# A mixture of experts on 15 slots: seven of them cut from two blocks of rows to one

**Profile.** How to read it: one execution, slowest core, us unless ns; L and a number is a source line. 1 busy time by engine, 2 the same in 40 slices (tenths; PEclk the granted TensorE clock), 3 DMA queues, 4 the chain that set the end, 5 groups by cost and what they waited for, 6 DMA issues and landing times. The chain is left out here.

```text
span 1068.8 us, 15315 instructions
## 1 busy us (share of the span) xinstructions
PE 958.6 (90%) x5718; PEld 620.8 (58%) x5718; DVE 662.3 (62%) x1021; ACT 538.6 (50%) x982; POOL 149.0 (14%) x126
## 2 busy tenths in 40 slices
PE   8999999999998747599999995899799989998997
PEld 4555544333333333499999982555478655544686
DVE  5667789888886254376777635555473387745733
ACT  3455446777778602388887824243252323333521
POOL 9100300020000106502111213000020300000200
PEclk9999999999999968699999997799899989989899
DMA  8434304010210017467676530030000370200001
GB/s 277 144 124 121 74 33 140 21 52 21 92 31 21 1 40 272 112 234 238 211 235 208 185 104 0 1 119 2 1 1 1 79 158 1 106 14 0 1 1 40
DMA packets 72020, 93.89 MB, mean 88 GB/s; under 512 B 20483, under 2 KB 49419, under 8 KB 71659
## 3 DMA queue, kind: packets, MB, share of 16 engines
q1 hardware_dynamic: 68587, 86.87, 26.5%
q0 software_dynamic: 2720, 6.04, 1.6%
q10 hardware_dynamic: 640, 0.00, 0.0%
HBM read 65.88 MB, written 17.33 MB: 78 GB/s over the span
## 5 line engine op out<-in xcount | busy, mean ns | idle before, releaser
L1104 DVE TENSOR_REDUCE negmax<-a_bank 128x2 f32<-128x1024 f32 (+2 forms) x240 | 260.9, 1114 | 44.0 <-PE a_bank L750 23.5
L1519 ACT ACTIVATE probs<-b_bank 128x512 f32<-128x512 f32 (+1 forms) x302 | 163.4, 589 | 128.0 <-PE b_bank L781 68.3
L792 PE MATMUL b_bank<-arena_r 64*128 64x512 f32 (+3 forms) x384 | 85.4, 443 | 17.9 <-ACT probs L1519 11.6
L820 PE MATMUL o_bank<-probs,vx 128*32 128x512 f32 (+3 forms) x548 | 100.4, 577 | 1.1 <-ACT probs L1519 1.1
L892 PE MATMUL b_bank<-parts_r,arena_r 128*128 128x256 f32 x720 | 89.1, 283 | 2.3 <-ACT probs L1577 2.3
L904 PE MATMUL a_bank<-arena_r 128*128 128x256 f32 x720 | 89.7, 285 | 0.0
L892 PEld LDWEIGHTS b_bank<-parts_r,arena_r 128*128 128x128 f32 x720 | 87.2, 191 | 2.7 <-ACT probs L1577 2.7
L904 PEld LDWEIGHTS a_bank<-arena_r 128*128 128x128 f32 x720 | 87.2, 192 | 0.0
L792 PEld LDWEIGHTS b_bank<-arena_r 64*128 64x128 f32 x384 | 37.6, 185 | 84.6 <-ACT probs L1519 49.8
L738 PE MATMUL a_bank<-arena_r 64*128 64x512 f32 (+3 forms) x384 | 81.8, 435 | 3.7 <-DVE negmax L1104 1.9
L1308 DVE TENSOR_TENSOR arena_r<-arena,arena_r 128x2048 fp32r<-128x2048 f32 x30 | 67.6, 2289 | 16.2 <-ACT arena_r L1568 16.2
(11 more groups left out here) (207 smaller groups left out, 1524.2 us busy)
## 6 DMA issues: line engine op xcount, KB each, us to landing
arena<-in_L_xattn_e_w SPq DMA_DIRECT2D x30, 1024.0 KB, 5.5
arena_r<-parts_r SPq DMA_DIRECT2D x42, 256.0 KB
arena_r<-scratch_kr SPq DMA_DIRECT2D x24, 256.0 KB, 10.2
scratch_kr<-parts_r SPq DMA_DIRECT2D x8, 512.0 KB
sent<-in_ctx SPq DMA_DIRECT2D x15, 256.0 KB, 3.3
oT<-sent SPq DMA_DIRECT2D x15, 256.0 KB, 5.2
arena_r<-scratch_k SPq DMA_DIRECT2D x12, 256.0 KB, 5.0
arena<-in_ctx SPq DMA_DIRECT2D x2, 1024.0 KB, 7.7
```

The lines of the kernel that those rows point to most:

```text
L792: mm = pe.matmul(banks[e][:, i * w:(i + 1) * w], k, q, start=True, stop=not a.causal, skip_group_check=i > 0)
L820: mm = pe.matmul(o_bank[at:at + w, q0:S], v_head(a, v_tile(a, b, kt), g * a.G + j), p, start=(kt == 0), stop=(kt == a.KT - 1), tile_positi ...
L1104: dve.tensor_reduce(negmax[:, gi % 2, half, qt, j:j + a.per_job], scores, AX.X, ALU.max, negate=True).then_inc(*a_free.next(step))
L1519: act.activation(prob_bufs[n % ring][:, 0:w], b_slot(key)[:, 0:w], ACT.Exp, scale=a.scale)\
```

**Starting point.**

- time, median of 3 runs (lowest to highest): 1068.32 us (1066.97 to 1071.98)
- time of the profiled execution: 1070.55 us
- its span in the trace: 1068.8 us
- TensorE busy, share of the span: 958.6 us, 90%
- VectorE, ScalarE, GpSimd busy: 662.3, 538.6, 149.0 us
- expert stage: first hidden matmul, end of the last output matmul: 444.96, 626.3 us
- in the stretch 525 to 550 us: PE, DVE, ACT, POOL busy: 25.00, 18.23, 19.73, 4.28 us
- the same stretch: DMA share, rate, TensorE's granted clock: 0.68, 222 GB/s, 1.00
- stretch 430 to 438 us: PE busy, DMA share: 0.90 us, 1.03
- stretch 438 to 445 us: PE busy, DMA share: 1.86 us, 0.12
- ScalarE's cast of one weight tile (128x2048): 1.90 us
- GpSimd's cast of one such tile, elsewhere in the kernel: 1.90 us
- GpSimd's issue of one indirect DMA: 0.96 to 1.05 us

**Task.**

```python
B, S, D, FF, E, K = 2, 512, 256, 1024, 8, 2
def _moe(x, rw, rb, w1, b1, w2, b2):
    xf = x.reshape(T, D)
    router_weights = softmax(xf @ rw + rb)
    topw, topi = top_k(router_weights, K)
    topw = softmax(topw)
    combine = zeros((T, E)).at[arange(T)[:, None], topi].add(topw)
    h = gelu(einsum('td,edf->etf', xf, w1) + b1[:, None, :], approximate=False)
    eo = einsum('etf,efd->etd', h, w2) + b2[:, None, :]
    return einsum('etd,te->td', eo, combine).reshape(x.shape)
x = _layernorm(x + _attn(x, x, x, ...))          # self-attention, causal, 16 heads
x = _layernorm(x + _attn(x, ctx, ctx, ...))      # cross-attention, 1024 keys
x = _layernorm(x + _moe(x, ...))
# second layer: self-attention, SwiGLU, cross-attention, SwiGLU, 4 heads
```

**Patch.** The 15 slots become eight of two blocks and seven of one (23 blocks instead of 30). The first full pairs of blocks of each expert go to large slots, what is left over to small ones; small work that finds no small slot takes a large one. The slots are worked in the order L, L, S, L, S, ..., L, S. VectorE's table work finds the places before the slots' experts (before, it was the other way round). The high part of the second weights is written by GpSimd instead of ScalarE. The scatter of row numbers comes after the loads of slots 0 and 1, and the slots' reads of them come one slot later.

```diff
-SLOT = 256
-SLOTS = (TOP * T + E * (SLOT - 1)) // SLOT
-ST = SLOT // P
+BLOCKS = (TOP * T + E * (P - 1)) // P
+LARGE = TOP * T // (2 * P)
+SMALL = BLOCKS - 2 * LARGE
+SLOTS = LARGE + SMALL
+ROWS = BLOCKS * P
+CASES = T // (2 * P)
+SLOT_NO = (0,) + tuple(n for i in range(SMALL) for n in (i + 1, LARGE + i))
+def blocks_of(s):
+    return 2 if SLOT_NO[s] < LARGE else 1
+def first_block(s):
+    return 2 * SLOT_NO[s] if SLOT_NO[s] < LARGE else LARGE + SLOT_NO[s]
...
 # TensorE
                 def slot_hidden(s):
...
-                            mm = pe.matmul(bank[:, 0:SLOT], w[m][:, c, f * P:(f + 1) * P],
-                                           slot_x(s % 2, n)[:, c, :], start=(i == 0), stop=(i == 3 * DC - 1))
+                            mm = pe.matmul(bank[:, 0:blocks_of(s) * P], w[m][:, c, f * P:(f + 1) * P],
+                                           slot_x(s, n)[:, c, :], start=(i == 0), stop=(i == 3 * DC - 1))
                 def slot_result(s):
...
-                    for t in range(ST):
+                    for t in range(blocks_of(s)):
...
 # VectorE: the table of places
-                need = ends[:, 0, 4:4 + E]
-                link(dve.tensor_scalar(need, rank[:, NT, :], 0.0, None, ALU.is_gt))
...
+                link(dve.tensor_tensor(above[:, :, :, :], count, case_no[:, :, :].unsqueeze(2).to_broadcast([P, 2, E, CASES]),
+                                       ALU.is_gt))
+                link(dve.tensor_reduce(ends[:, 0, :, 4:4 + E], above[:, :, :, :], AX.X, ALU.add))
...
+                dve.tensor_copy(place_no[:, :, :], placed[:, :, :]).then_inc(*vec.next("places"))
...
                 dve.tensor_copy(slot_e[:, :], slot_ef[:, :]).then_inc(*vec.next("slot_e"))
...
-                dve.tensor_copy(place_no[:, :, :], placed[:, :, :]).then_inc(*vec.next("places"))
...
                 def low_w(kind, s):
-                    dve.wait_ge(*act_done.when((kind, s)))
+                    dve.wait_ge(*(act_done if kind == "w1" else pool_done).when((kind, s)))
...
 # ScalarE
-                high_w("w1", 0)
+                high_w(0)
                 high_x(0)
                 high_x(1)
-                high_w("w1", 1)
+                high_w(1)
                 gelus(0)
-                high_w("w2", 0)
                 for s in range(SLOTS):
                     if s + 1 < SLOTS:
                         gelus(s + 1)
                     if s + 2 < SLOTS:
                         high_x(s + 2)
-                        high_w("w1", s + 2)
-                    if s + 1 < SLOTS:
-                        high_w("w2", s + 1)
+                        high_w(s + 2)
...
 # GpSimd, behind the scatter of the rows
+                def high_w2(s):
+                    if s >= 2:
+                        pool.wait_ge(*a_full.when(("eo", s - 2)))
+                    pool.wait_ge(*w2_load[s % 2].when(s))
+                    pool.tensor_copy(w2_part(s % 2, 0), w2_part(s % 2)).then_inc(*pool_done.next(("w2", s)))
+
+                high_w2(0)
+                for s in range(2):
+                    pool.wait_ge(*slot_in[s].when(s))
                 for t in range(NT):
+                    if t == TB:
+                        high_w2(1)
                     for k in range(TOP):
                         pool.indirect_dma_start(ids, IndirectOffsetOnAxis(ap=place_no[:, k, t:t + 1], axis=0),
                                                 token_id[:, k, t:t + 1], None).then_inc(*ids_out.next("all", 16))
                 for s in range(SLOTS):
                     pool.wait_ge(*ids_in[s % 2].when(s))
                     pool.wait_ge(*a_free.when(("eo", s)))
-                    for t in range(ST):
...
+                    for t in range(blocks_of(s)):
...
+                    if s + 2 < SLOTS:
+                        high_w2(s + 2)
...
 # SyncE's queue
                 for s in range(1, SLOTS):
                     if s + 1 < SLOTS:
                         slot_tokens(s + 1) if s + 1 >= 2 else None
                         first_weights(s + 1)
                     second_weights(s)
-                    if s == 1:
+                    if s == 2:
                         sp.wait_ge(*ids_out.when("all"))
-                    slot_ids(s - 1)
+                    if s >= 2:
+                        slot_ids(s - 2)
+                slot_ids(SLOTS - 2)
                 slot_ids(SLOTS - 1)
```

More of the change, by code:

```diff
@@ L30, with rows_of @@
 TOP = 2
-SLOT = 256
-SLOTS = (TOP * T + E * (SLOT - 1)) // SLOT
-ST = SLOT // P
+BLOCKS = (TOP * T + E * (P - 1)) // P
[9 more added lines that the diff above has]
+    return 2 * SLOT_NO[s] if SLOT_NO[s] < LARGE else LARGE + SLOT_NO[s]
+def rows_of(s):
+    return slice(first_block(s) * P, (first_block(s) + blocks_of(s)) * P)
 class Signal:
@@ L240, in first_layer @@
               ("sa0", B - 1, 3, TB - 1, 1, SA0_UNITS - 1): [("stack", "ca0", "k", u, c) for u in (2, 3) for c in range(DC)]}
-    fills = {("pv", "ca0", t // 8, t // 2 % 4, t % 2 * 4): ("fill", t) for t in range(SLOTS)}
+    fills = {("pv", "ca0", t // 8, t // 2 % 4, t % 2 * 4): ("fill", t) for t in range(-(-ROWS // (2 * P)))}
     each, steps = {kind: iter(of) for kind, of in kinds.items()}, []
@@ L390, in program @@
         slot_no = sb("slot_no", [1, SLOTS])
+        case_no = sb("case_no", [P, 2, CASES])
         slot_ef = sb("slot_ef", [1, SLOTS])
         slot_e = sb("slot_e", [1, SLOTS], U32)
[L394 removed]
+        no_token = lg[0:ROWS // (NT * E), :, :].rearrange("p t e -> p (t e)").bitcast(U32)
         def table(n, *shape, at=[0]):
@@ L410, in program @@
         rank = table((NT + 1) * E, NT + 1, E)
-        ends = table(4 * (4 + E), 4, 4 + E)
+        above = table(2 * E * CASES, 2, E, CASES)
+        ends = table(8 * (4 + E), 4, 2, 4 + E)
+        pair_row = table(4 + E, 4 + E)
+        base = table(1, 1)
+        single_row = table(E, E)
+        moved = table(E, E)
+        end_of = table(2 * E, 2 * E)[0:1]
+        wrapped = table(SMALL, SMALL)[0:1]
         place = table(NT * E, NT, E)
-        past = table(SLOTS * E, SLOTS, E)[0:1]
+        past = table(SLOTS * 2 * E, SLOTS, 2 * E)[0:1]
         token_id = table(TOP * NT, TOP, NT).bitcast(U32)
-        slot_id = table(SLOTS * ST, SLOTS, ST).bitcast(U32)
+        slot_id = table(BLOCKS, BLOCKS).bitcast(U32)
         b2 = table(D, D)[0:E]
@@ L435, in w2_part, with slot_hid, slot_x, slot_in_rows @@
             return room[:, at + 2048 * i:at + 2048 * (i + 1)]
[L437 to L444, removed]
+        def slot_hid(s, part):
+            at = 16384 + 4096 * (s % 2) + 2048 * part
+            return arena_r[:, at:at + 2048].rearrange("p (c t) -> p c t", c=FC)[:, :, 0:blocks_of(s) * P]
+        def slot_x(s, part):
+            return parts_r[:, s % 2, part, 0:DC * blocks_of(s) * P].rearrange("p (c t) -> p c t", c=DC)
         slot_gelu = probs[:, :, :].rearrange("p i t -> p (i t)").rearrange("p (c t) -> p c t", c=FC)
-        xS = [oT[:, i, :].rearrange("p (t d) -> p t d", t=ST) for i in range(2)]
-        yS = [x[:, :].rearrange("p (t d) -> p t d", t=ST) for x in (sums, rest)]
+        def slot_in_rows(s):
+            return oT[:, s % 2, 0:blocks_of(s) * D].rearrange("p (t d) -> p t d", d=D)
+        def slot_out_rows(s):
+            return (sums, rest)[s % 2][:, 0:blocks_of(s) * D].rearrange("p (t d) -> p t d", d=D)
         back = arena_f[:, 8192:8192 + TOP * NT * D].rearrange("p (k t d) -> p k t d", k=TOP, t=NT)
@@ L503, in v_head @@
             return vx[:, tile * 272 + h * 17:tile * 272 + h * 17 + 32]
-        sent = nc.dram_tensor("sent", (SLOTS * SLOT, D), F32, kind="Internal").ap()
-        returned = nc.dram_tensor("returned", (TOP * T + SLOTS * SLOT, D), F32, kind="Internal").ap()
-        ids = nc.dram_tensor("ids", (SLOTS * SLOT, 1), U32, kind="Internal").ap()
+        sent = nc.dram_tensor("sent", (ROWS, D), F32, kind="Internal").ap()
+        returned = nc.dram_tensor("returned", (TOP * T + ROWS, D), F32, kind="Internal").ap()
+        ids = nc.dram_tensor("ids", (ROWS, 1), U32, kind="Internal").ap()
         def bias_columns_of(att, which="kq"):
@@ L557, in program @@
         filled = signal("filled")
-        sent_out = signal("sent_out")
+        sent_out = [signal(f"sent_out{b}") for b in range(B)]
         b1_load = [signal(f"b1_load{i}") for i in range(2)]
@@ L903, in slot_result @@
                                 pe.wait_ge(*vec.when(("h", s, f // PIECE)))
-                            mm = pe.matmul(pair[:, t * D:(t + 1) * D], slot_hid(s % 2, m)[:, f, t * P:(t + 1) * P],
+                            mm = pe.matmul(pair[:, t * D:(t + 1) * D], slot_hid(s, m)[:, f, t * P:(t + 1) * P],
                                            w[n][:, f, :], start=(i == 0), stop=(i == 3 * FC - 1))
@@ L1282, in experts_step @@
-                link(dve.tensor_tensor(past[:, :, :], ends[0:1, 3, 4:4 + E].unsqueeze(1).to_broadcast([1, SLOTS, E]),
-                                       slot_no[:, :].unsqueeze(2).to_broadcast([1, SLOTS, E]), ALU.is_le))
```

(68 more changed lines are left out.)

34 lines of the change are left out of this document (16 added, 18 removed).

**Effect.** The kernel now needs 4.0% more time.

The changed kernel takes 1111.18 us, median of 4 runs (1110.03 to 1114.24), against 1069.38 us for the kernel before in the same comparison: ratio 1.0395, 95% interval 1.0361 to 1.0429. It is slower by 4%, although TensorE has 23 blocks of rows to work on instead of 30. The profiled execution's span is 1108.0 us, 39.2 us longer.

A forecast was written before the change was run, and what follows sets the result against it. TensorE, never idle in the expert stage's steady part, was taken as the bound. 31 us saved less 14 idle leaves 17: 1068.3 - 17 - 5 + 3 - 1 = 1048 us, stated as 1049; range 1036 to 1062 us.

The forecast's parts named there:

- TensorE bounds the stage, and a one-block slot saves output matmuls: Expert stage: TensorE never idle in the steady part; a one-block slot has 24 output matmuls (2.9 us) instead of 48.
- The idle time ahead of each small slot's hidden product: GELUs, cast and subtraction take 5.7 to 6.0 us, output matmuls cover 3.3: 2.3 us idle in six small slots.
- The step that failed: Idle time before small slots' hidden products, 2.3 us each in six, takes 14 us back, so 17 us are kept.
- The price of a 128-column matmul: Small slots' hidden products: 0.09 us per matmul in an unbroken run, an estimate, making 4.3 us for 48.
- The way by which the prediction saw the kernel come out slower: Small slots' hidden matmuls cost about 0.21 us each, 42 us more in all, near 1088 us; slower by over 0.5%: 0.09.
- The start: Start of the expert stage: TensorE's waits for the rows of slots 0 and 1 shrink, 5 us taken off.
- The 0.8 us of more table work: Start of the expert stage: VectorE's table work takes 0.8 us more before the 5 us gain.
- The row numbers beside slots 0 to 2: Row numbers run beside slots 0 to 2, GpSimd reaches their scatters and casts late: 3 us lost.
- The end: End of the kernel: the last slot scatters one block less, 1 us gained.

**Why the prediction was wrong.**

The forecast was 1049 us, 19 us less than before; the kernel took 1111.18 us, 4% more than the kernel before (ratio 1.0395). **The main cause is TensorE's clock.** One-block slots leave TensorE idle for about 4 us in each pair of slots; the granted clock then falls from 1.00 to 0.50 and stays there for some 13 us, so that the next small hidden product takes 10.5 us in place of 5.6. With that idle time filled by unneeded matmuls and nothing else changed, the kernel took 1082.4 us (ratio 1.0129): about 28 of the 42 us lost came back.

- **TensorE bounds the stage, and a one-block slot saves output matmuls: right.** Its output product takes 3.1 us in place of 6.0.
- **The idle time ahead of each small slot's hidden product: seen, but too small.** The step said that the chain from the GELUs over the cast to the subtraction takes 5.6 us and leaves 2.3 us idle. The trace has 4.0 us. GpSimd's cast is 1.2 to 1.5 us of that: beside it VectorE's subtraction takes 3.5 to 3.8 us instead of 2.29. With the cast put back on ScalarE, the subtraction took 2.3 us, the idle time was 2.54 us, close to the forecast's 2.3, and the kernel 1102.8 us (ratio 1.0333), some 7 us less. The forecast had said that this cast doesn't shorten the chain; it lengthens it. The Trainium skill, "SBUF — State Buffer", section on SBUF's two separate sides, says that a VectorE operation with two SBUF inputs and a GpSimd operation that reads SBUF exclude each other on a shared port for a whole instruction. The trace agrees: a cast from 587.20 to 589.10 us and a subtraction begun at 587.74 share 1.36 us, and the subtraction took 1.22 us longer.
- **The step that failed: idle time was counted once, at its own length.** 2.3 us of idle time in six pairs were booked as 2.3 us lost each, 14 us in all. Each such stretch cost its length and then 6.3 us more in slower matmuls, against the kernel with the idle time filled: 4.9 us in the hidden product (10.3 us of TensorE's time for 5.4), 0.35 us in the transposes and 1.05 us in the next output product. The trace of before had the sign of it: from 430 to 445 us, where TensorE waited for the first rows, its granted clock (third number from the end) reads 0.50:

```profile
438.00:445.00 7.00, 1.86 (x9) 1.52 (x9) 0.69 (x1) 0.60 (x1) 5.47 (x6) 0.50 0.12 13
```

The Trainium skill, "TensorE: Matmul & The Clock Gate", Part 1, calls the throttled state the default one, which activity releases; the trace agrees with 1.00 in the unbroken work of the kernel before and 0.50 behind the 4 us, but not all activity released it here: 48 matmuls of 128 columns without a gap, 10.3 us, left it at 0.50.
- **The price of a 128-column matmul: wrong.** I put 0.09 us, from a row in which such matmuls, of half the rows of the array, alternate with others. At full clock 48 of them take 5.58 us, 0.116 us each, against 0.121 for 256 columns. So a small slot's hidden product saves 0.2 us, not 1.5: 7 times 1.3, about 9 us of the forecast gain never existed. Widened to 256 columns they made the changed kernel faster (1093.6 us, ratio 1.025, in place of 1.0395), because the clock then came back within the hidden product, where behind those of 128 columns it stayed at 0.50 until the output product.
- **The way by which the prediction saw the kernel come out slower** was a price of 0.21 us for a 128-column matmul, 10.3 us for a small slot's hidden product and some 1088 us (1048 and its 42 us make 1090). The 10.3 us came true by luck: 0.21 us was taken for a property of the shape, and it is the half clock. At full clock the same product took 5.58 us.
- **The start: 5 us gained forecast, 0.8 measured.** The scatter of row numbers behind the first two slots' loads does bring the first rows sooner: in the kernel before, with this move alone, the first hidden product started 6.1 us earlier. But in the changed kernel the experts' numbers come after the places, and SyncE, which works in order, waits for them ahead of the stores that free the buffers of the next key projections: the first weights' load is issued at 409.01 us instead of 404.97, TensorE idles 2.5 and 6.0 us where it idled 3.5 and 0.2, and the second weights of slot 0 are requested at 433.09 instead of 427.33. The 0.8 us of more table work missed this order. That is read from the two traces; no run had the table's order put back. The start also differs between traces: four further kernels with this table and this order of scatters and loads began their first hidden product between 441.6 and 446.0 us.
- **The row numbers beside slots 0 to 2: 3 us lost forecast, about 10 measured** in the kernel before with their scatter moved alone, which as a whole took as long as without it (ratio 1.0023, 0.9995 to 1.005). In the changed kernel the weights of slot 2, requested at 453.13 us, reach ScalarE only at 465.15; from 456 to 460 us the DMA engines moved 31 GB/s, where they moved 222 GB/s in the steady part of the kernel before.
- **The end: 1 us gained forecast, 5.1 measured** from the last output product to the end of the kernel. It is 442.5 us in the kernel before and 442.3 with the scatter moved alone, 437.4 in the changed one and 434.3 to 439.2 in five further kernels with the new slots and table, so it comes with these two. Some 1.6 us of it are a shorter wait of TensorE for the slots' results (5.78 us for 7.34); the rest is open.

Without the half clock and the cast on GpSimd the sum would have come out nearly even, and still without the gain that was forecast: with the idle time filled and the cast on ScalarE the kernel took 1071.4 us (ratio 1.0048), 23.1 us for a pair of slots against 23.7. Taking work from TensorE left the chain over ScalarE and VectorE to set the pace, and a 128-column hidden product was no shorter.

**What to carry to other kernels.**

Before work is taken from TensorE, look for the chain on the other engines that this work now covers: where less work leaves TensorE waiting some microseconds, the wait can be the smaller part of the cost, and the clock behind it the larger (here 4.0 us and 6.3 us). The smaller slot paid only in the matmuls that it removed; matmuls that keep their number and lose half their columns may gain nothing, so find the exact shape, in full-height tiles and an unbroken run, before pricing it. A cast handed to GpSimd isn't free when VectorE works on two SBUF operands at that moment (3.51 us for 2.29 here).

**What the runs showed of the hardware that I had not expected.**

- Matmuls of fp32r words on 128x128 weights stand 0.116 us apart with 128 columns (5.58 / 48) and 0.121 us with 256 (5.82 / 48), at full clock, and about 0.219 us with 128 at the half clock (10.5 / 48).
- After an idle stretch of 4.0 us, the clock was back at 1.00 about 6 us after the first matmul where all matmuls had 256 columns (from 555.28 us to before 562), and stayed at 0.50 for some 13 us where the first 48 had 128 (560.72 to 574), though TensorE was busy without a gap in both. The same 128-column matmuls did not bring a full clock down where they followed without idle time.
- Behind idle stretches of 2.54 us the clock fell as well, but only within the 48 matmuls of 128 columns that followed, which took 8.6 to 10.1 us; behind one of 1.34 us it fell some 1.8 us into them (8.88 us). In the kernel before, with 256 columns, 1.45 us of idle time at 455.5 us left it at 1.00. Whether stretches of 1.3 to 2.5 us would bring it down without the 128-column matmuls was not tried.
- Making a product twice as wide as needed made the changed kernel 1.4% faster (ratio 1.025 to the kernel before, in place of 1.0395).
